# A first Silu on ScalarE ahead of a four-layer kernel's sines and tangents

**Profile.** The page is one execution under the profiler, slowest core; times in us unless marked ns, Lnnn a source line. Parts: engine busy times, 40 slices in busy tenths (PEclk is TensorE's granted clock), DMA queues, the critical chain, the costliest instruction groups (busy, mean ns, idle before and its releaser), DMA issues.

```text
span 1925.7 us, 35233 instructions
## 1 busy us (share of the span) xinstructions
PE 1597.5 (83%) x13418; PEld 1179.9 (61%) x13500; DVE 1100.0 (57%) x2653; ACT 928.7 (48%) x1454; POOL 543.7 (28%) x592
## 2 busy tenths in 40 slices
PE   4676878677766788989989897979999977999977
PEld 2343666565555566657767665657777745777754
DVE  4665764466565557656564757464645653554454
ACT  3886555454466454333545342334445433554533
POOL 0016246333345231041111101530221173331133
PEclk8556897786788788888999998879999987999977
DMA  8002344432334222021222000132323224443311
GB/s 233 8 9 71 119 128 157 125 114 86 115 105 131 84 90 74 12 78 55 92 67 86 17 2 7 37 94 84 115 95 123 99 77 132 133 139 127 104 33 39
DMA packets 112805, 168.22 MB, mean 87 GB/s; under 512 B 13824, under 2 KB 85376, under 8 KB 112512
## 3 DMA queue, kind: packets, MB, share of 16 engines
q0 software_dynamic: 34336, 125.07, 20.1%
q1 hardware_dynamic: 78304, 40.90, 7.3%
HBM read 134.47 MB, written 31.46 MB: 86 GB/s over the span
## 4 chain that ended last, share of the span: by engine, by line
PE 50%; DVE 21%; issue 11%; POOL 7%; DMA 6%; ACT 5%; SPq 1%; DVEq 0%; POOLq 0%; ACTq 0%
PE ring L864 10%; PE ring L893 7%; PE ring L1004 7%; PE py L925 6%; PE ring L1013 5%; POOL sorted_x L755 4%; DMA wbuf<-in_we,widx 3%; DVE probs L1498 3%; PE ring L838 2%; POOL ybuf L785 2%; PE ring L839 2%; ACT probs L1090 2%; PE ring L899 2%; DVE mx L1506 2%; PE ring L985 1%
## 5 line engine op out<-in xcount | busy, mean ns | idle before, releaser
L766 POOL DMA_INDIRECT wbuf<-in_we,widx x202 | 194.4, 962 | 637.1 <-DVE yo L1473 405.0
L1102 ACT ACTIVATE probs<-ring 128x1024 f32<-128x1024 f32 (+1 forms) x256 | 235.0, 918 | 263.9 <-PE ring L893 263.3
L1004 PE MATMUL ring<-xsT,wbuf 128*128 128x128 f32 x1616 | 246.0, 301 | 74.3 <-DMA wbuf<-in_we,widx 65.5
L1004 PEld LDWEIGHTS ring<-xsT,wbuf 128*128 128x128 f32 x1616 | 224.2, 213 | 95.8 <-issue 82.4
L893 PE MATMUL ring<-additive 128*128 128x256 bf16 (+2 forms) x942 | 235.4, 326 | 14.2 <-issue 14.2
L1145 ACT ACTIVATE hT<-ring,wbuf 128x128 f32<-128x128 f32 x496 | 141.4, 369 | 196.3 <-PE ring L1004 196.1
L1498 DVE SCALAR_TENSOR_TENSOR probs<-probs,ring 128x1024 f32<-128x1024 f32 x128 | 156.2, 1221 | 129.5 <-ACT probs L1090 126.6
L864 PE MATMUL ring<-qs,ks 32*128 32x256 f32 (+1 forms) x1536 | 180.1, 319 | 30.5 <-DVE probs L1498 25.5
L1013 PE MATMUL ring<-wbuf,hT 128*128 128x128 f32 x1304 | 198.5, 294 | 3.0 <-DVE hT L1460 1.3
L1013 PEld LDWEIGHTS ring<-wbuf,hT 128*128 128x128 f32 x1304 | 176.4, 204 | 34.2 <-issue 27.7
L925 PE MATMUL py<-probs,vb 128*32 128x128 f32 (+1 forms) x3072 | 194.7, 378 | 2.9 <-ACT probs L1095 2.8
(11 more groups left out here) (213 smaller groups left out, 2514.7 us busy)
## 6 DMA issues: line engine op xcount, KB each, us to landing
xsb<-sorted_x SPq DMA_DIRECT2D x52, 256.0 KB
sorted_y<-yo SPq DMA_DIRECT2D x52, 256.0 KB, 2.3
sorted_x<-vcb SPq DMA_DIRECT2D x2, 2560.0 KB, 17.7
wbuf<-in_we,widx POOLq DMA_INDIRECT x202, 4.4
sorted_x<-xn,pos POOLq DMA_INDIRECT x160, 2.2
ybuf<-sorted_y,pos POOLq DMA_INDIRECT x160
out<-x SPq DMA_DIRECT2D x8, 256.0 KB
probs<-in_sel SPq DMA_DIRECT2D x1, 1024.0 KB, 5.9
```

The lines of the kernel that those rows point to most:

```text
L766: nc.gpsimd.indirect_dma_start(wbuf[:, slot, 0:n], None, t[f"we{l}"], bass.IndirectOffsetOnAxis(ap=widx[:, h, i:i + 1], axis=0)).then_inc( ...
L1004: last = mm(buf[:, 0, c * P:(c + 1) * P], wbuf[:, n % NW, c * P:(c + 1) * P], xsT[:, s_, (i % QUAD) * P:(i % QUAD + 1) * P], start=True, s ...
L1102: release(go(probs[:, (TILE_P[item] - 1) % NB, :, 0:w], buf[:, :, 0:w], ACT.Exp, scale=SM))
```

**Starting point.**

| | before |
|---|---|
| time, median of 3 (lowest to highest) | 1927.37 us (1920.01 to 1929.72) |
| the profiled execution | 1927.6 us, its span 1925.7 us |
| TensorE matmuls busy | 1597.5 us (83%) |
| VectorE busy | 1100.0 us (57%) |
| ScalarE busy | 928.7 us (48%) |
| GpSimd busy | 543.7 us (28%) |
| mean granted TensorE clock | 0.863 |
| chain that ended last | TensorE 50%, VectorE 21%, issue 11%, GpSimd 7%, DMA 6%, ScalarE 5% |

**Reference program.**

```python
# layer 0, attention (16 heads of 8)
logits = jnp.einsum('bhqd,bhkd->bhqk', Q, K) / scale
attn = jnp.sin(OMEGA_0 * logits)
out = jnp.einsum('bhqk,bhkd->bhqd', attn, V)
# layer 0, ffn (top 2 of 8 experts)
probs_BSE = jax.nn.softmax(logits_BSE.astype(jnp.float32), axis=-1)
weights_BSK, indices_BSK = jax.lax.top_k(probs_BSE, TOP_K)
norm_weights_BSK = jax.nn.softmax(weights_BSK, axis=-1)
act_BSEF = jax.nn.silu(gating_BSEF)
# layer 1: local and clustered attention with softmax; one expert of 8 by floor(key) mod 8, relu
# layer 2: decaying scan with a sigmoid gate; a dense ffn with weights rounded to -1, 0, 1, relu
# layer 3: causal softmax attention; top 2 of 8 experts, relu
```

**Change tried.** One activation is added on ScalarE ahead of all its other work, behind the first wait (that for `rounder`, a column of a constant). It writes a column of `gam`, which is written again in layer 2 before it is first read.

```diff
             act.wait_ge(prepared, 1)
+
+            me.own(go(gam[:, 0:1], rounder[:, :], ACT.Silu))
             for item in order("ACT"):
                 kind, l, g, i = item
                 a = min(l, 2)
```

**Estimate beforehand.** The prediction took ScalarE as the fullest engine where the change acts, busy 41.22 of 46.00 us from 37 to 83 us. About 14 us before 140 us and 1 after 160, less about 1, gave 1927 - 14 = 1913 us, range 1902 to 1925.

**After the run.** The edit saved 0.82% of the run time.

| | before | after |
|---|---|---|
| time, median (lowest to highest), 4 runs each | 1928.51 us (1920.01 to 1929.72) | 1911.74 us (1906.69 to 1913.30) |
| the profiled execution, its span | 1927.6 us, 1925.7 us | 1913.3 us, 1911.5 us |
| ScalarE busy | 928.7 us | 901.0 us |
| mean granted TensorE clock | 0.863 | 0.869 |

The ratio of the mean times is 0.9918, with a 95% interval from 0.9892 to 0.9945: the kernel is faster by 0.8%, about 16 us.

What follows compares the result with a forecast made beforehand.

Steps and rivals of the forecast that it cites:

- The main cause: ScalarE in layer 0: 21 + 1 table loads of 1.283 us removed, 28.2 us of its time; faster by over 0.5%, chance 0.67.
- The set with Silu holds sine, tangent and Silu: ScalarE's function tables: one set holds all three functions, so a first Silu in layer 0 loads it for good.
- The load that the new Silu brings lies in the wait for x and costs nothing: Kernel start: the added load, about 1.3 us, is hidden while the first x's DMA holds the chain until about 21 us.
- Two thirds of the time of the 17 loads before 140 us: Layer 0 before 140 us: of 21.8 us of loads, 14 us gained, as TensorE and VectorE soon limit instead.
- The four loads after 160 us: Layer 0 beside dispatch on GpSimd: removing these four table loads gives about 1 us.
- The lead is carried to the end, less 1 us: All work behind the gain: its order is fixed, so the lead should last to the end, less about 1 us.
- The way to the other side: A later TensorE-bound stage: denser TensorE work lowers its granted clock and loses the lead, about 1932 us; slower, chance 0.03.

**Why the prediction was right, and where its steps were off.**

**The main cause, as predicted.** The kernel is faster by 0.8% (1911.74 us against 1928.51 us; predicted 1913 us) because table loads of 1.283 us each are gone from ScalarE in layer 0, where they stood in front of sines and tangents. 17 of them lay between 37 and 140 us. From the first write of `qs` (the prepared queries, at 34 us before) to layer 0's 23rd sine (at 128 us before) the changed kernel took 80.9 and 79.7 us in two traces; the kernel before, its unchanged copy and three variants that keep these loads or their time took 92.2 to 94.0 us: 12.9 us by the averages of the stretches. With an Identity put in each load's place that delays ScalarE by as much (1.41 us), the same stretch took 92.7 us again, so the gain there is ScalarE's time. By the median of whole runs, though, that kernel stood 5.5 us below the kernel before (ratio 0.9971, 0.9952 to 0.9990). Three other variants, two of which gained nothing in this stretch, stood 2.4 to 3.7 us below it in the same comparison. Where these microseconds come from stays open, and so about a third of the gain over the whole run isn't shown to be this cause. That the time came out within 2 us of the 1913 is luck in part: executions of one program spread by 17 to 20 us.

**The set with Silu holds sine, tangent and Silu.** Right: 31 loads became 9, as the load that the new Silu brings takes the place of one at 13.56 us, and ScalarE's busy time fell by 27.7 us, where 22 loads of 1.283 us make 28.2.

**The load that the new Silu brings lies in the wait for x and costs nothing.** The traces agree: with an Identity in place of the Silu, which moves only that first load, the stretch from `qs` to the 23rd sine took 93.9 us against 94.0, and the run 1921.73 us against 1925.39, ratio 0.9981 (0.9958 to 1.0004), which is not told from no gain. The 16 us of the change don't come from there.

**Two thirds of the time of the 17 loads before 140 us, 14 us, since TensorE and VectorE soon limit instead.** The sum was nearly right (12.9 us measured), but TensorE's 74 and VectorE's 65 busy us were a reason to count less than all, not for two thirds, and the loads are not worth the same: that the sum fits is luck in part. From the 1st to the 11th sine 8 loads gave 7.5 us (37.4 us became 29.9); from the 13th to the 18th 4 loads gave nothing (19.48 and 19.47 us); from the 18th to the 23rd 4 loads gave 3.1 us (18.6 us became 15.5, averages). The remaining 2.3 us lie where the traces spread by as much. With the Silu moved behind the first 9 loads, the time from the 11th to the 23rd sine fell by 3.0 us for 7 loads, where an even share would have given 5.8. The prediction reasoned from ScalarE being the fullest engine; in the section in which nothing was gained it was busy 18.62 of 19.48 us. There, in the changed kernel, it waits 0.5 to 1.5 us for VectorE or TensorE in front of activations that had no wait before.

**The four loads after 160 us, about 1 us.** Off: they gave 0.8 us between 163 and 176 us (13.4 us became 12.6), and nothing was left of it at the Silu of the first expert tile. In a variant that removes only the last of the loads, that Silu waited 10.85 us for TensorE, where it waited 8.97 us in the kernel before and 9.71 in its copy, so the freed time became waiting. From the 23rd sine to that Silu the changed kernel took 63.8 us and the kernel before 63.1 to 63.6. The step that failed is to count ScalarE's time beside dispatch as worth anything.

**The lead is carried to the end, less 1 us.** Right in kind. In the traces of the changed kernel and the one before the lead was 11.5 us at 191 us, 16.5 at 1311 and 14.2 at the last gate activation (1920 us before); in the second trace of the changed kernel, against the same one, 14.3, 13.0 and 13.0. The lead moved both ways behind 191 us, and other kernels moved as well: the copy of the kernel before from 0.6 to -1.6 us, the one with the Silu behind the first 9 loads from 2.2 us at 191 us to 10.7 at the last gate. So the predicted loss of 1 us is too small to be read here.

**The way to the other side, a lower clock of TensorE.** It didn't come: the granted clock was 0.65 in place of 0.57 from 37 to 83 us, and 0.869 in place of 0.863 over the run. Nor is the higher clock what made the gain. From the 18th to the 23rd sine the traces with the loads took 18.9 us at a granted clock of 0.50 and 18.4 to 18.6 us at 0.68 to 0.69; those without them took 15.5 to 15.6 us at 0.72. There the clock is worth up to 0.5 us and the loads about 3. From the 1st to the 11th sine the time was 37.35 us at 0.55 and 37.44 us at 0.59, against 29.9 us at 0.67 without the loads; what 0.67 alone would give there no run shows.

**What to carry to other kernels.**

Count the table loads of ScalarE and see which functions displace each other; then look whether one set holds them all, as a single small activation of the right function ahead of the others can keep it loaded. Don't price a load by how busy its engine is: here it was worth 0.94 us of its 1.28 in one section, nothing in the next, where ScalarE was busy 96% of the time, 0.78 us in the one after, and nothing in front of a wait for data. And for a change of under 1% compare the times between the same instructions in several traces, an unchanged copy among them: here whole runs spread by 17 to 20 us, the stretch from `qs` to the 23rd sine by less than 2, and the time between two well chosen sines by 0.1.

**What the runs showed of the hardware that wasn't expected.**

- A table load in a full queue costs 1.41 us from start to start (Identity to sine 2.41 us with it, 1.00 us without), not 1.28 us: without it the two activations overlap by 0.11 us, and the load overlaps with neither.
- A load runs ahead of its activation's wait: the one at 62.38 us in the kernel before ended 1.17 us before the router's tangent could start, and cost nothing.
- An Identity of 128x1590 out of SBUF takes 1.54 us and delays the next activation by as much as a load does (1.41 us). From the 1st to the 11th sine 8 of them took 37.35 us and 8 loads 37.44 us.
- TensorE's granted clock was 0.50 or 0.69 over the same work with the same loads, and the section took 18.91 or 18.41 us.
